# Moving the input loads of a fused attention and mixture-of-experts layer to another DMA queue

**Profiler page.** How to read it: one execution, slowest core, us unless ns; L and a number is a source line. 1 busy time by engine, 2 the same in 40 slices (tenths; PEclk the granted TensorE clock), 3 DMA queues, 4 the chain that set the end, 5 groups by cost and what they waited for, 6 DMA issues and landing times.

```text
span 4799.1 us, 51120 instructions; the slowest of 8 cores (4785.1 to 4799.1 us)
## 1 busy us (share of the span) xinstructions
PE 3897.5 (81%) x19288; PEld 1853.9 (39%) x19288; DVE 1192.6 (25%) x1819; ACT 859.9 (18%) x1317; POOL 136.7 (3%) x240
## 2 busy tenths in 40 slices
PE   0026767577675775799999999999999999999997
PEld 0014434244342442344444444444444444444443
DVE  2223444434344343311122111211112111221112
ACT  1323242232423323001100110001100011001100
POOL 0000000000000000000000000000000000000000
PEclk9998888788888886699999999999999999999999
DMA  4332232332323223143433534343434534344434
GB/s 104 83 84 46 52 62 46 58 55 52 62 45 60 54 54 59 28 88 67 85 64 75 91 63 77 73 84 68 84 69 74 93 66 78 69 79 76 77 68 123
DMA packets 332253, 335.22 MB, mean 70 GB/s; under 512 B 300625, under 2 KB 301009, under 8 KB 307153
## 3 DMA queue, kind: packets, MB, share of 16 engines
q0 software_dynamic: 68544, 241.19, 28.0%
q1 hardware_dynamic: 262324, 82.38, 8.6%
q10 hardware_dynamic: 1152, 8.39, 0.4%
HBM read 499.69 MB, written 8.39 MB: 106 GB/s over the span
## 4 chain that ended last, share of the span: by engine, by line
PE 75%; DMA 10%; DVE 5%; issue 5%; ACT 4%; SPq 0%; DVEq 0%; ACTq 0%; POOLq 0%
PE psF L983 29%; PE psF L941 14%; PE psF L948 14%; PE psF L558 6%; DMA atT<-prob 6%; PE psF L804 5%; DVE acc L878 3%; PE psF L764 3%; ACT scob L668 2%; PE psF L902 1%; DMA xstage<-xin 1%; PE psF L600 1%; PE psF L861 1%; DMA atT<-wstream 1%; DVE bno L317 1%
## 5 line engine op out<-in xcount | busy, mean ns | idle before, releaser
L983 PE MATMUL psF<-w2b,hbuf 128*128 128x512 bf16 x6336 | 1370.4, 379 | 25.3 <-ACT hbuf L962 25.3
L941 PE MATMUL psF<-xnf_own,w1b 128*128 128x512 bf16 x3168 | 1201.7, 379 | 0.0
L948 PE MATMUL psF<-xnf_own,w1b 128*128 128x512 bf16 x3168 | 1201.6, 379 | 0.0
L983 PEld LDWEIGHTS psF<-w2b,hbuf 128*128 128x128 bf16 x6336 | 618.7, 98 | 777.0 <-issue 33.7
L1000 DVE SCALAR_TENSOR_TENSOR acc<-psF,gat,acc 128x512 f32<-128x512 f32 x512 | 384.3, 751 | 2072.0 <-PE psF L983 2072.0
L962 ACT ACTIVATE hbuf<-psF,b1t 128x512 bf16<-128x512 f32 x396 | 251.0, 685 | 2540.6 <-PE psF L941 2339.2
L941 PEld LDWEIGHTS psF<-xnf_own,w1b 128*128 128x128 bf16 x3168 | 310.2, 98 | 375.8 <-issue 2.6
L948 PEld LDWEIGHTS psF<-xnf_own,w1b 128*128 128x128 bf16 x3168 | 310.1, 98 | 374.2 <-issue 1.0
L764 PE MATMUL psF<-atT,vbuf 128*128 128x128 bf16 x1600 | 133.7, 245 | 182.7 <-DMA atT<-prob 181.6
L705 DVE TENSOR_REDUCE amx<-scob 128x1 f32<-128x1152 f32 (+7 forms) x128 | 232.9, 1820 | 14.6 <-DVE scob L699 1.1
L679 PE MATMUL psF<-kbuf,qbuf 128*128 128x512 bf16 (+1 forms) x192 | 73.0, 381 | 195.5 <-ACT scob L668 195.5
(11 more groups left out here) (77 smaller groups left out, 1700.3 us busy)
## 6 DMA issues: line engine op xcount, KB each, us to landing
w2b<-wstream POOLq DMA_DIRECT2D x72, 1408.0 KB, 12.7
w1b<-wstream POOLq DMA_DIRECT2D x90, 1024.0 KB, 10.1
xstage<-xin SPq DMA_DIRECT2D x16, 1024.0 KB, 6.1
w1b<-wstream POOLq DMA_DIRECT2D x18, 512.0 KB, 7.9
wrA<-wstream POOLq DMA_DIRECT2D x16, 512.0 KB, 6.6
wrB<-wstream POOLq DMA_DIRECT2D x16, 512.0 KB, 7.9
wvb<-wstream POOLq DMA_DIRECT2D x8, 1024.0 KB, 9.1
y<-acc ACTq DMA_DIRECT2D x8, 1024.0 KB, 10.8
```

The source lines that it names most:

```text
L941: mm0 = T(lambda t_, dc=dc, fci=fci, wslot=wslot, ps=ps0: t_.matmul(ps[:], w1b[:, wslot, dc, fci * 128:(fci + 1) * 128], xnf_own[:, dc, 0: ...
L948: mm1 = T(lambda t_, dc=dc, fci=fci, wslot=wslot, ps=ps1: t_.matmul(ps[:], w1b[:, wslot, dc, fci * 128:(fci + 1) * 128], xnf_own[:, dc, 51 ...
L983: mm = T(lambda t_, fc=fc, tcq=tcq, wslot=wslot, ps=ps: t_.matmul(ps[:], hbuf[:, fc, tcq * 128:(tcq + 1) * 128], w2b[:, wslot, fc, :], sta ...
```

**Starting point.**

| what | value |
|---|---|
| time, median of 2 runs | 4804.6 us |
| the profiled execution's own time | 4800.63 us |
| its span on the slowest core | 4799.1 us (cores 4785.1 to 4799.1) |
| TensorE busy | 3897.5 us, 81% |
| VectorE / ScalarE busy | 1192.6 us / 859.9 us |
| mean granted TensorE clock | 0.930 |
| sibling chunks of p0 | from 14.5 to 134.6 us |
| own chunks of p0 | from 134.6 to 328.6 us |

**Computes.**

```python
xn = layernorm(x)                        # x: 4 x 2048 x 2048, f32
# attention, 16 heads of 128, causal
q, k, v = heads(xn @ Wq + bq), heads(xn @ Wk + bk), heads(xn @ Wv + bv)
attn = softmax(where(causal, q @ k.T / sqrt(2048), -inf))
a = merge(attn @ v) @ Wp + bp
# mixture of experts on xn: 2 shared and 16 routed experts, D_FF 1408
out = xn + sum(relu(xn @ sw1[n]) @ sw2[n])          # n = 0, 1
s = sigmoid(xn @ centroids.T); g = top4(s) / sum(top4(s))
out += sum(g[:, j] * (relu(xn @ rw1[j]) @ rw2[j]))  # j = 0 .. 15
return x + a + out
```

**Change tried.** The load of x is issued by GpSimd instead of SyncE. For head 0, the four tiles of K (512 columns each; 0 and 1 from own rows, 2 and 3 from sibling rows) are computed in the order 2, 3, 0, 1, and every evacuation of a K tile, not tile 0's alone, waits for the old readers and writers of its kbuf slot.

```diff
@@ stage p0, for each chunk ct
-            td = DMA("sync", "dxa" if sb == 0 else "dxb", lambda s, ct=ct, sb=sb:
+            td = DMA("gpsimd", "dxa" if sb == 0 else "dxb", lambda s, ct=ct, sb=sb:
                      s.dma_start(out=xstage[:, sb, :], in_=d_x[ct]), wait=xs.w())
@@ mk_ktile(tt)
-                    if tt == 0:
+                    if h not in kprep_old:
                         kold = kb.w()
@@ both evacuations of a K tile
-                            wait=[mm] + (kold if tt == 0 else []) + B_("bkt").r())
+                            wait=[mm] + kold + B_("bkt").r())
@@ make_prep(h)
-            for tt in range(4):
+            for tt in ((2, 3, 0, 1) if h == 0 else (0, 1, 2, 3)):
                 th.append(mk_ktile(tt))
```

**Forecast.** The prediction took staging's serial chain of load, statistics, scaling and transpose on SyncE's queue as the bound. 4804.6 us less 56 (sibling chunks) plus 15 (own chunks) gave 4764 us, 8 in 10 between 4744 and 4788.

**After the run.** Change in run time: -0.51%.

With the change the kernel took 4783.2 us (median of 27 runs) against 4803.4 us (26 runs) before. Runs in which one die ran at a lower granted clock are left out of the ratio: it is 0.9949, 95% interval 0.9929 to 0.9968. That is 24.5 us less (15 to 34), faster by 0.5%. The profiled execution took 4770.5 us, and its slowest core spanned 4769.0 us against 4799.1 us.

The account below looks back on a forecast made before the run.

Parts of the forecast that it names:

- The mechanism: Staging, sibling chunks: load stands behind transpose on SyncE's queue, 15.0 us a chunk; on GpSimd's it waits only for its buffer.
- The size of the gain: Staging, eight sibling chunks: 8.0 us a chunk instead of 15.0, from 4.4 us transposes slowed by 3.6 us; removes 56 us.
- 6.2 us a chunk of DMA time: Staging, sibling chunks: time the DMA engines need per chunk, 0.41 x 120.1 / 8, read from the profile before.
- The own chunks: Staging, own chunks: loads two chunks ahead start just before the lo transpose, six times at 2.5 us, giving back 15 us.
- The order of the K tiles: Head 0 after staging: the new order brings nothing, as all K tiles wait for weight tile wrA, 7.01 us.
- The sum: Whole kernel: 4804.6 - 56 + 15 = 4764 us, with later stages unchanged.
- The rival: Own chunks: both serial transposes of all eight lose 4.4 us to loads, 70 us, giving 4819 us; no separate chance given.

**Why the prediction was right, and which of its terms missed.**

**The mechanism: right.** The prediction said that the sibling chunks pay load, statistics, scaling and transpose issue one after the other, because the load of the next chunk stands behind the transpose on SyncE's queue, and that a load which waits for its buffer alone takes this apart. That is the main cause of the 0.5%: with the queue of the loads changed and nothing else, the kernel took 0.9937 of the time before (0.9908 to 0.9966), as with the full change (0.9949), and the sibling chunks went from 119.1 to 79.1 us on core 2 (81.7 us with the full change). It is the order that counts, not GpSimd: with the loads back on SyncE's queue, but issued two chunks ahead, the sibling chunks took 62.5 us and the kernel 4743.7 us.

**The size of the gain: too high where it mattered.** The prediction put a sibling chunk at 8.0 us, for 56 us of gain: the 4.4 us of a transpose and 3.6 us for meeting a load. Measured were 8.4 us a chunk on core 3 (gain 50 us) and 10.2 us on core 2 (gain 37 us), and the slowest core sets the time. The prediction slowed only the transposes, and put the chain through them. On core 3 this is what happened: the chain ran over transposes, which took 9.7 us to land at the median (8.0 reckoned), while loads took 7.3 us. On core 2 the transposes took 7.1 us, and the chain ran over the loads. Those the prediction had left at 6.4 us, but beside transposes on another queue they took 12.0 us. Without the transposes of the sibling chunks, the same loads took 5.1 us on core 2 (5.1 to 5.4 us on all cores) and the chunks 49 to 50 us in all.

The two groups of cores differ in how the two stage buffers run. On cores 0, 2, 4 and 6 they ran in lockstep: both came free 3.9 us apart, and the next two loads landed together 9 to 18 us later, with VectorE and ScalarE idle meanwhile. There the sibling chunks took 77 to 82 us. On the other cores the chunks came more evenly, 5 to 9 us apart from the third on, and took 67 to 70 us in all; with only the queue changed, cores 1 and 7 ran so and needed 63 us, though core 5 took 76 us without lockstep. On one queue, with the loads behind the transposes, no core fell into lockstep and the chunks took 60 to 65 us. So most of what the second queue costs in the sibling chunks goes with the lockstep; no run forced it or kept it away alone, so that it is the cause is likely but not shown.

With both kinds of transfer in one queue, the packets of the eight chunks took 46 us of DMA time, that is packet time over 16 engines (DMA share 0.73 of 62.5 us); in two queues 62 us on core 2 (0.76 of 81.7 us) and 51 us on core 3 (0.76 of 67.1 us). The prediction's 6.2 us a chunk of DMA time, read where loads and transposes followed each other in one queue, holds for one queue (46 / 8 = 5.7 us) and was too low for two in lockstep (62 / 8 = 7.8 us).

The Trainium skill, in "DMA: Bandwidth & Descriptors", section "Queues, rings and completion order", says that each DMA engine takes turns between its queue rows, a whole packet at a time. The trace agrees in so far as both kinds of transfer slow down at once on core 2 (loads 12.0 against 5.1 us, transposes 7.1 against 4.3 us). The sum of their DMA time grows by a few long load packets: packets over 1 us make up 21 us of it on core 2, against 2 us without the transposes, while the median packet stays at 0.31 to 0.32 us. What holds these packets up, no run here shows.

**The own chunks: right in kind.** The prediction gave back 15 us for loads in flight beside the transposes on the own chunks' chain; measured were 10.9 us on core 2 and 9.6 us on core 3. The place was another one. The second transpose of an own chunk, that of the low part, took as long as before (4.3 us), where the prediction had put 2.5 us more on it; SyncE's issue of the transpose ahead of it grew from about 2 to 4.1 us while a load was in flight. When each load waited until the lo transpose had landed, the own chunks took 192.5 us, against 193.0 us before and 203.9 us with the change.

**The start: missed.** The sum had no term for it. On the new queue two loads, 2 MB, leave at 1.6 us, beside the small constants that VectorE's first work waits for. On core 2 the last of them took 9.11 us to land instead of 4.56 us, and the statistics began 5.0 to 7.6 us later on cores 1 to 3. With the first load held back until the constants had landed, they began at 15.2 us on core 2 (15.5 before). With this wait and the one in the own chunks together, the kernel took 4753.0 us, in one run.

**The order of the K tiles: right.** The prediction gave it nothing, since every K tile of head 0 waits for a weight tile loaded after staging. With the change, the K matmuls of core 2 begin right behind that weight load (307.73 + 5.04 us, then 313.28 us), and with the queue changed but not the order, the time behind staging was the same, 4460 to 4463 us on cores 0 to 3 against 4461 to 4466 us.

**The sum** on core 2: 5.0 - 37.4 + 10.9 = -21.4 us, measured in whole 24.5 us less (15 to 34). Predicted were -56 + 15 = -41 us. The gap of some 20 us at the end of staging is 19 us too much gain in the sibling chunks and 5 us for the start, less 4 us too much loss in the own chunks. The time fell within the range, near its upper end, because the range was wide enough for a miss of this size and because the last error ran against the other two: that much is luck. The rival (slower, 4819 us) was refuted: the own chunks lost 11 us and not 70.

**What stays open:** what starts the lockstep. Cores 0, 2, 4 and 6 ran in it in each profile with the loads on GpSimd's queue beside the transposes: with the full change, with only the queue changed, and with two waits added (the first load on the constants, the own chunks' loads on the low part's transpose). The other cores did not with the full change, but core 3 fell into it late with only the queue changed, and core 7 for one pair of chunks with the waits. Without the transposes the buffers also came free close together, but the loads landed in 5.1 to 5.4 us, so that little was lost. Nor was a second queue other than GpSimd's tried.

**What to carry to other kernels.**

When a load stands behind a store or a transpose in one queue, first move its issue ahead in program order; a second queue gives the same lookahead, but its transfers can then compete with the first queue's, as those of GpSimd's did here. Here the reordering brought 59.6 us and the second queue 24.5 us. On core 2 the reordered kernel was 36.7 us ahead at the end of staging: 6.2 us from the start, 19.2 us from the sibling chunks, 11.3 us from the own ones. Price such an overlap with both transfers slowed, and look at what else is in flight when the new queue first starts.

**What the runs showed of the hardware that was not expected.**

- With loads on GpSimd's queue and transposes on SyncE's, the packets of eight sibling chunks took 62 us of DMA time on core 2 and 51 us on core 3, against 46 us (core 2) for about the same bytes on one queue. The packets of the loads' queue took 5.0 us per MB on core 2, against 2.8 us per MB without the transposes (core 5), with the median load packet at 0.31 to 0.32 us in both: a few long packets make the difference.
- A load in flight on another queue made SyncE's issue of a transpose slower, 4.0 us at the median of core 1 against 2.1 us when the load was held back until the transposes had landed, while the next transpose landed in 4.3 us as before.
- The Trainium skill, in "DMA: Bandwidth & Descriptors", section "Issuing engine by pattern", sends simple loads to SyncE. The whole kernel bears that out for loads beside transposes (0.9876 of the time before with the loads on SyncE's queue two chunks ahead, 0.9949 with them on GpSimd's), but without transposes beside them loads from GpSimd's queue landed in 5.4 us, so the queue by itself was not slow.
